# A graph layer on one core: at the fifth gather of a chunk GpSimd waits for TensorE's edge groups instead of landed rows

**Profiler page.** One profiled execution on the slowest core, in us unless ns is written; L12 is line 12 of the kernel. 1 busy time (PEld: TensorE's weight loads), 2 busy tenths in 40 slices (PEclk: granted clock), 3 DMA queues, 4 the chain that ended last, 5 costly groups with the idle time before them and its releaser, 6 DMA issues. The chain is left out here.

```text
span 3840.1 us, 51934 instructions
## 1 busy us (share of the span) xinstructions
PE 3051.9 (79%) x16304; PEld 2658.0 (69%) x16304; DVE 1200.8 (31%) x2874; ACT 400.2 (10%) x1010; POOL 2475.0 (64%) x2784
## 2 busy tenths in 40 slices
PE   4787777777777887878778888777888888888885
PEld 3666666666666766666666666666778778777775
DVE  5222222222223222222222222333444444444313
ACT  1000000000000000000000000000212122212232
POOL 5666666666666666666666666666666666666343
PEclk8878787777778777777777767766989989999898
DMA  7444444443444333333333333333555555555775
GB/s 184 120 122 121 120 123 131 126 122 119 122 122 136 96 96 94 96 96 96 96 94 96 96 95 115 94 93 116 170 174 183 192 191 186 171 178 183 246 250 203
DMA packets 276981, 524.37 MB, mean 137 GB/s; under 512 B 60783, under 2 KB 180331, under 8 KB 276716
## 3 DMA queue, kind: packets, MB, share of 16 engines
q0 software_dynamic: 121152, 331.40, 29.4%
q1 hardware_dynamic: 154396, 190.17, 15.5%
q10 hardware_dynamic: 1296, 1.24, 0.1%
HBM read 458.71 MB, written 63.91 MB: 136 GB/s over the span
## 5 line engine op out<-in xcount | busy, mean ns | idle before, releaser
L678 POOL DMA_INDIRECT arena<-rows_dram,arena x2396 | 2278.0, 951 | 1139.2 <-issue 616.1
L1864 PE MATMUL bank<-arena 128*128 128x128 f32 x4836 | 1197.3, 356 | 683.1 <-DMA arena<-rows_dram,arena 609.1
L1864 PEld LDWEIGHTS bank<-arena 128*128 128x128 f32 x4836 | 925.5, 239 | 931.6 <-DMA arena<-rows_dram,arena 608.3
L1459 DVE TENSOR_TENSOR arena<-arena,bank 128x256 f32 x807 | 340.2, 422 | 2063.5 <-PE bank L1868 2040.8
L1868 PE MATMUL bank<-arena 128*128 128x128 f32 x4836 | 867.9, 329 | 0.0
L1868 PEld LDWEIGHTS bank<-arena 128*128 128x128 f32 x4836 | 799.0, 244 | 1.6 <-issue 1.3
L1719 PE MATMUL bank<-arena 128*128 128x256 f32 x2400 | 606.8, 393 | 1.8 <-DVE zcol L1473 1.6
L1719 PEld LDWEIGHTS bank<-arena 128*128 128x128 f32 x2400 | 448.4, 199 | 51.7 <-issue 2.4
L1381 DVE TENSOR_TENSOR arena<-bank,arena 128x1408 f32<-128x1408 f32 x222 | 355.5, 1604 | 13.2 <-issue 11.8
L1773 PE MATMUL bank<-arena 128*128 128x128 f32 x1152 | 156.6, 295 | 0.0
L1773 PEld LDWEIGHTS bank<-arena 128*128 128x128 f32 x1152 | 153.5, 213 | 1.0
(11 more groups left out here) (227 smaller groups left out, 1485.6 us busy)
## 6 DMA issues: line engine op xcount, KB each, us to landing
arena<-in_L_ffn_W_dram SPq DMA_DIRECT2D x112, 512.0 KB, 4.5
arena<-in_L_ffn_W_dram SPq DMA_DIRECT2D x44, 1024.0 KB, 6.4
arena<-rows_dram,arena POOLq DMA_INDIRECT x2418, 2.8
xs_dram<-zslot SPq DMA_DIRECT2D x25, 1224.0 KB, 6.0
arena<-xs_dram SPq DMA_DIRECT2D x56, 136.0 KB, 3.1
rows_dram<-arena SPq DMA_DIRECT2D x50, 128.0 KB, 1.9
arena<-in_L_gnn_weights_dram SPq DMA_DIRECT2D x6, 1024.0 KB, 11.2
arena<-ys_dram SPq DMA_DIRECT2D x8, 640.0 KB, 7.9
```

The lines of the kernel that those rows point to most:

```text
L678: nc.gpsimd.indirect_dma_start(out=gath[:, slot, :], out_offset=None, in_=rows_dram[l], in_offset=bass.IndirectOffsetOnAxis(ap=idx_ring[:, ...
L1459: nc.vector.tensor_tensor(acc, acc, edge_bank(l, s, q)[:, 0:KD * WC].rearrange("p (k r n) -> p k r n", k=KD, r=REL), ALU.add).then_inc(S[" ...
L1864: nc.tensor.matmul(edge_bank(l, s, q)[:, 0:WC], gath[:, slot, 0:P], onehot[:, slot, :], start=first, stop=last)
```

**Old kernel.**

| what | us |
|---|---|
| median of 3 runs | 3846.57 (3845.84 to 3849.79) |
| the profiled execution | 3841.85 |
| its span, first to last instruction | 3840.1 |
| layer 0, first gather to last | 29 to 1173 |
| layer 1 | 1182 to 2326 |
| layer 2 | 2331 to 3589 |
| the rest of the experts and the output | 3589 to 3840 |

**Task.**

```python
def _rgcn_layer(x, W, root, bias, src, dst, seg):        # 3 layers of this: 3125 nodes, 103125 edges, 8 relations
    agg = jax.ops.segment_sum(x[src], seg, num_segments=N_REL * N_NODES)
    agg = agg.reshape(N_REL, N_NODES, -1)
    return jnp.einsum('rnd,rde->ne', agg, W) + x @ root + bias
...
xn = _layernorm(x, axis=-1)
x = x + _L0_gnn_ref(xn, ...) + _L0_mix_ref(xn[None], ...)[0]     # the mix is a linear attention
x = x + _L0_ffn_ref(_layernorm(x, axis=-1)[None], ...)[0]        # 8 experts, the best 2 of each node
```

**Modification.** The wait behind the fifth gather of a chunk stays in its place, and counts something else: PE's finished edge groups instead of landed rows. At tile u of the span (u is 4, 15 or 26 there) it asks for `(u + 1 - 14) // 3` groups of the span, rounded down, beside all groups of the spans before. So at u = 4 three groups of the span before may still be open, at u = 15 none of this span's need be done, and at u = 26 four of this span's must be. POOL can then be 14, 16 and 15 tiles ahead of PE's finished groups. In the first span of a layer the wait at u = 4 is left out.

```diff
+LEAD = 14
...
                             for j in range(n):
                                 gather(CH * a + j)
-                                if j in REST_AFTER:
-                                    wait_apart(pool, s_gath[CH * a + j - 1], gathered(l, CH * a + j - 1, s.m))
+                                if j in REST_AFTER and not (is_first(s) and CH * a + j < LEAD):
+                                    wait_apart(pool, "group_mm", GROUPS * l + SG * s.m + (CH * a + j + 1 - LEAD) // GT)
```

**After the run.** Faster: a run takes 7.7% less time than it did.

The changed kernel takes 3553.7 us (median of 8 runs, 3550.8 to 3562.5) against 3849.0 us for the kernel before on the same chip: a ratio of 0.9235, with a 95% interval of 0.9225 to 0.9245. That is 7.65% less time; 3585 us was forecast, in a range of 3550 to 3680. The profiled execution of the changed kernel has a span of 3549.4 us, 290.7 us less than the 3840.1 of before.

The account below looks back on a forecast made before the run. POOL's gather issue plus its wait for landed rows was taken as the bound: 286.6 us of waits, less 6.1, 3.0 and 16, leaves 261.5 us off 3841.85, so 3580, forecast as 3585 us on the median's scale (range 3550 to 3680).

Parts of the forecast that it names:

- POOL is the bound, and the landed wait is paid in full: All layers: POOL sets the pace; its waits ahead of sixth gathers cost 286.6 us beyond the usual 0.30 us gaps.
- The sum, layer by layer: Excess waits: 76.5 us layer 0, 77.0 layer 1, 24.6 and 108.5 layer 2; less 6.1, 3.0 and 16.
- The new wait costs nothing: Behind each chunk's fifth gather: the wait for PE's groups is already fulfilled, except at the layer's starts.
- one wait of some 6 us: Start of layer 1: POOL waits once for PE's fourth group, so 6.1 us are not gained.
- The start of layer 2: First span of layer 2: POOL keeps some 2.3 of 5.2 us and 3 are lost to PE's late groups.
- Layer 2 from span 7: Last 17 full spans: 92 of 108.5 us gained, spans of 46 to 48 us instead of 52.6.
- PE's waits should fall by about as much as POOL's: PE's waits for gathered rows: expected to shrink by about what POOL no longer waits.
- the clock would rise: PE's granted clock: expected to rise a little as its waits for rows shrink.
- Layer 2's last spans: Rival, chance 0.14: the last 17 spans gain nothing because weights make rows land late; 3678 us.
- The new wait does not hold POOL: Denies a rival, chance 0.06: new wait stops POOL as long, with PE staying at 1.2 GHz; 3847 us.
- The third: Rival, slower 0.09, mostly this: layer 2's gathers delay 72 weight loads by 4.8 us each; 3915 us.

Follow-up runs that it names:

- e3: Changed kernel with the old wait for landed rows back in layer 2 only, the new wait kept in layers 0 and 1: 3690.6 us.
- e4: Kernel before, with a second wait for landed rows behind the tenth gather of a chunk: 4132.3 us.
- e9: Kernel before, with the wait behind the fifth gather asking for the chunk's first gather's rows instead of the fourth's: 3554.0 us.
- e5: Kernel before, with the wait behind the fifth gather asking for the third gather's rows instead of the fourth's, first occasion: 3664.4 us.
- e8: Kernel before, with the wait behind the fifth gather asking for the third gather's rows instead of the fourth's, second occasion, another chip: 3609.8 us.
- e6: Changed kernel with the copy of a chunk's indices moved behind the eighth gather of the chunk before, except in a layer's first span: 3427.3 us.

**Why the prediction was right, point by point.**

**POOL is the bound, and the landed wait is paid in full.** Right, and tested three times: e3 put a layer's wait back and got its price back (138.8 waited, 136.9 taken), e4 doubled it (287.9 and 283.6), and e9 asked for a row old enough to have landed and got the changed kernel's time. That the idle time ahead of the gathers and the span fell by the same amount (291.1 and 290.7 us) agrees, but is no test by itself: whatever shortens a span takes idle time from an engine whose work stays the same.

**The sum, layer by layer.** The first gather of layer 1 starts at 1095.56 us in place of 1181.63, that of layer 2 at 2170.47 in place of 2331.29, and the last gather of all at 3292.50 in place of 3588.13. So 86.1 us come from layer 0 and the step to the next, 74.8 from layer 1 with its step, 134.8 from layer 2, and the end gives 4.9 back (290.7 in all). Forecast were 76.5, 77.0 - 6.1 = 70.9 and 24.6 - 3.0 + 92 = 113.6. Layer 0 gave 9.6 us more than forecast: the gaps at its sixth gathers fell by 79.2 us (one of 3.3 us was put down to "issue" before and stood outside the 76.5), its gathers took 3.1 us less, and the step from its last gather to the first of layer 1 took 6.4 us in place of 9.8.

**The new wait costs nothing.** Right for layers 0 and 1 and for layer 2. At the start of layer 1 one wait of some 6 us was forecast; it is 5.14 us and ends where DVE starts to add the fourth group. POOL's gather and DVE's adding, in the changed kernel:

```profile
1135.58 0.94 POOL L679 DMA_INDIRECT arena<-rows_dram,arena  x1 [5.14 <-PE bank L1869]
```

```profile
1134.95 0.42 DVE L1460 TENSOR_TENSOR arena<-arena,bank 128x256 f32 x1 [2.24 <-PE bank L1869]
```

From the layer's first gather to this one it took 41.3 us before (1181.63 to 1222.93) and 40.0 now.

**The start of layer 2: the 3.0 us I took off were too much.** The fourth group is there before POOL asks, and POOL does not stop:

```profile
2203.99 0.42 DVE L1460 TENSOR_TENSOR arena<-arena,bank 128x256 f32 x1 [2.14 <-PE bank L1869]
```

```profile
2205.64 0.95 POOL L679 DMA_INDIRECT arena<-rows_dram,arena  x1 [0.30 <-issue]
```

PE runs its first groups of this layer faster than before: the fourth adding starts 33.5 us behind POOL's first gather of the layer (2170.47), and stood 38.1 us behind it before (2331.29 to 2369.35). The granted clock over these groups was 0.92 (2195 to 2204 us) where it was 0.59 (2357 to 2369 us); the sum had taken the time of before as given.

**Layer 2 from span 7: the term that was mis-sized.** I took 92 of 108.5 us and kept 16 back for rows that land late beside the weights. Nothing was to be kept back: 17 spans of 52.6 us became 46.3, 6.3 x 17 = 107 us, what POOL needs by itself (46.2 forecast). PE's waits for rows fell from 132.3 to 47.2 us. The late landing itself stayed: by the last count that the trace has of each, 150 of the 561 gathers of these spans landed more than 5 us behind their issue, and 102 before. What I had wrong is that PE must then wait: it waited 28 times in place of 77.

**PE's waits should fall by about as much as POOL's.** They fell by half of it, from 609.1 us to 458.1; the rest is mostly PE's own work, done at a higher clock. I had forecast that the clock would rise "a little" and had not counted what that does to PE's busy time.

**The rivals.** Layer 2's last spans did gain. The new wait does not hold POOL, and PE did not stay at 1.2 GHz. The third, that gathers crowd out weights, did not come. The page of the changed kernel seems to speak for it:

```profile
arena<-in_L_ffn_W_dram SPq DMA_DIRECT2D x112, 512.0 KB, 4.6
arena<-in_L_ffn_W_dram SPq DMA_DIRECT2D x44, 1024.0 KB, 12.2
```

The 1 MB loads stand at 12.2 us, and at 6.4 before. But that is no delay. A median on the page holds only the loads whose landing could be told. In the changed kernel the trace has 571 of the 576 counts of the 36 second-weight loads of the slots, so none of these is in the median, and the 12.2 us are of the eight other loads (L561, now L562) alone. Those took as long before:

```profile
DMA to landing us min/median/max: 6.7/12.4/14.4
```

```profile
DMA to landing us min/median/max: 9.0/12.2/13.9
```

For the slots' second weights, the last recorded count came 6.2 us behind the issue before and 6.5 us now (medians of 36). For their first weights (L530, now L531), before and now:

```profile
DMA to landing us min/median/max: 3.5/4.5/6.4
```

```profile
DMA to landing us min/median/max: 3.6/4.7/7.7
```

That is 0.2 to 0.3 us later, where the rival needed 3.9, and PE waits for no weights in layer 2. The Trainium skill's rule (DMA: Bandwidth & Descriptors, "Queues, rings and completion order"), that a DMA engine takes turns between its queues, spoke for this rival; the delay in this trace is those 0.2 to 0.3 us. In the experts behind layer 2, PE's waits for weights grew from 2.8 to 7.6 us, which is most of the 4.9 us that the end gave back, if both belong together, which was not tried.

**What to carry to other kernels.**

When an engine that only issues transfers is the pace, a wait on its queue is paid in full, and what counts is whether it is already fulfilled when it is reached: a wait for the chunk's first row in place of its fourth, a wait for work fourteen tiles back, or no wait at all gave the same time here to within 0.3%. Before crediting a pause on such a queue with making room for other transfers, look whether anyone waits for those. Before reading a median of landings as a delay, look which transfers are in it. Then look at the gaps that are left on the queue: a copy that its next instruction depends on cost 0.95 us a chunk, and 0.36 us when it was moved a few gathers ahead.

**What the runs showed of the hardware that was not expected.**

- The same kernel can run in two courses: in the last 17 spans of layer 2 POOL waits 97 us or 19 us for rows (e5, e8; 3664 or 3610 us in the medians), with 1 MB of weights issued 1.2 to 2.5 us or, from span 8 on, 3.5 to 7.3 us behind a span's first gather.
- Behind a copy on POOL whose result the next gather does not need, the gap was 0.16 us, less than the 0.30 between two gathers; behind one that it needs, 0.75 us.
- The mean granted clock of PE went with the pace of the gathers: 0.764 in e4 (4132 us), 0.801 before, 0.842 in the changed kernel and 0.858 in e6 (3427 us), with the same PE instructions in all of them. From 0.801 to 0.842 these took 160 us less busy time.
